# Storing the first-round expert rows to DRAM and gathering them back by index, in a two-layer graph network kernel

## The diff under test

The rows of the eight first rounds are no longer placed by products. VectorE copies each round's `BY` to one of four buffers, SyncE stores it to an array in DRAM (1025 rows; the last holds zeros), and GpSimd, when all eight stores have landed, gathers five blocks of 125 rows by an index computed on VectorE (nodes of a further round point at the zero row). VectorE scales the gathered rows by `G` and adds them to `X`, after the low part of the ninth round and ahead of what it does for the tenth. Further rounds keep their placement. The load of `Wkv1` now waits for these adds, and the loads of further experts' weights are issued between the stores.

```diff
@@ -168,6 +170,10 @@
         zf = sb("zf", [1, 2])
         zt = sb("zt", [128, 1])
         iz = sb("iz", [1, 1], I32)
+
+        gidx = sb("gidx", [128, NT], U32)
+        gint, gnum = sb("gint", [128, 2, NT], I32), sb("gnum", [128, 4, NT])
+        y_dram = nc.dram_tensor("y_dram", (1025, 512), F32, kind="Internal").ap()
         arena = (nc.sbuf_base + 63) // 64 * 64
         sb("slab", [128, 48320 + 16])
         AR = nc.alloc_sbuf_tensor_at("AR", [128, 48320], F32, offset=arena)
@@ -273,7 +279,9 @@
         d_e1 = [sem("d_e1_%d" % i) for i in range(4)]
         d_e2 = [sem("d_e2_%d" % i) for i in range(4)]
         d_wh = [sem("d_wh%d" % i) for i in range(4)]
-        d_out = sem("d_out")
+        d_out, d_zero, d_back = sem("d_out"), sem("d_zero"), sem("d_back")
+        d_rows = [sem("d_rows%d" % q) for q in range(4)]
+        gidx_ready, x_gath = sem("gidx_ready"), sem("x_gath")
         pool_const, pool_mix, pool_c, pool_xl, pool_xs, pool_wl = (
             sem("pool_" + n) for n in ("const", "mix", "c", "xl", "xs", "wl"))
         pe_full = [sem("pe_full%d" % i) for i in range(4)]
@@ -330,6 +338,8 @@
         XS = ar(0, 4, 768)
         h1 = [ar(3072 + 512 * q, 4, 128) for q in range(2)]
         yh, yl = ([fr("y%s%d" % (x, q), oZ + 1024 * q + 512 * i, 512) for q in range(2)] for i, x in enumerate("hl"))
+        ybuf = [ar(29776 + 512 * q, 512) for q in range(4)]
+        GT = ar(35920, NT, 512, p=P)
         krow = ar(oZ + 2560, N)
         MT, fbh, fbl = (fr(n, oZ + o, w, p=8) for n, o, w in (("MT", 3200, N), ("fbh", 3832, 512), ("fbl", 4344, 512)))
         BH, BY = PS[:, 3072:3584], PS[:, 3584:4096]
@@ -728,9 +738,9 @@
 
             def back(r, last=False):
 
-                pe.wait_ge(pt_ready, r + 1)
-                for y, ready in ((yh, yh_ready), (yl, yl_ready)):
-                    pe.wait_ge(ready, r + 1)
+                pe.wait_ge(pt_ready, r - 7)
+                for y, ready, n in ((yh, yh_ready, r - 7), (yl, yl_ready, r + 1)):
+                    pe.wait_ge(ready, n)
                     for c in range(NT):
                         ins = te.matmul(PS[0:P, 512 * c:512 * c + 512], PTx[r % 2][:, cols(c)], y[r % 2][:, :],
                                         start=False, stop=False, skip_group_check=True)
@@ -749,14 +759,20 @@
                     had = dict(pe.have)
                     te.wait_ge(by_full, r)
                     te.sem_inc(by_full, left)
-                    back(r - 1, True)
+                    if i:
+                        back(r - 1, True)
+                    else:
+                        for c in range(NT):
+                            te.matmul(PS[0:P, 512 * c:512 * c + 512], zer[0:P, 0:P], zer[0:P, :], start=False, stop=False,
+                                      skip_group_check=True).then_inc(rows_done, 1)
                     for _ in range(11):
                         te.matmul(BH[0:P, :], zer[0:P, 0:P], zer[0:P, :], start=True, stop=True)
                     pe.have = had
                 with te.Else():
                     had = dict(pe.have)
                     up(r, te.value_load(imore[0:1, 1, i:i + 1], min_val=0, max_val=N))
-                    back(r - 1)
+                    if i:
+                        back(r - 1)
                     down(r)
                     if i < MORE - 1:
                         more(i + 1)
@@ -780,8 +796,6 @@
                 down(e)
                 if e < 6:
                     begin.append(te.value_load(ioff[0:1, e + 2:e + 3], min_val=0, max_val=N))
-                if e:
-                    back(e - 1)
             pe.wait_ge(more_ready, 1)
             more(0)
             psum.free = [[], [], [], [(h1_ready, ROUNDS), (yl_ready, ROUNDS)]]
@@ -1570,21 +1584,33 @@
 
 
             def sel_turned(r, base):
-                if r > 1:
-                    dv.wait_ge(back_done, r - 1)
+                if r > 9:
+                    dv.wait_ge(back_done, r - 9)
                 ve.tensor_scalar(PTx[r % 2][:, :], krow, base, pcol[:, 0:1], ALU.subtract, ALU.is_equal).then_inc(pt_ready, 1)
 
             def low(r):
-                dv.wait_ge(yh_ready, r + 1)
+                dv.wait_ge(yh_ready, r - 7)
                 ve.tensor_tensor(yl[r % 2][:, :], BY, f32(yh[r % 2][:, :]), ALU.subtract).then_inc(yl_ready, 1)
 
             flag = ctx.enter_context(ve.register("more_dve"))
+
+            def from_dram():
+
+                for c in range(NT):
+                    dv.wait_ge(d_back, 16 * NT)
+                    ve.scalar_tensor_tensor(out=X[0:P, c, :], in0=GT[:, c, :], scalar=sc[0:P, 2, c:c + 1],
+                                            in1=X[0:P, c, :], op0=ALU.mult, op1=ALU.add).then_inc(x_gath, 1)
 
             def more(i):
                 r, left = 8 + i, MORE - i
                 ve.reg_load(flag, imore[0:1, 0, i:i + 1])
                 with ve.If_lt(flag, 1):
-                    ve.wait_ge(pt_ready, r)
+                    if i == 0:
+                        had = dict(dv.have)
+                        from_dram()
+                        dv.have = had
+                    if i:
+                        ve.wait_ge(pt_ready, i)
                     ve.sem_inc(pt_ready, left)
                     ve.wait_ge(yl_ready, r)
                     ve.sem_inc(yl_ready, left)
@@ -1592,20 +1618,46 @@
                     had = dict(dv.have)
                     sel_turned(r, mkey[:, i:i + 1])
                     low(r)
+                    if i == 0:
+                        from_dram()
                     if i < MORE - 1:
                         more(i + 1)
                     dv.have = had
 
+            def rows_in_dram():
+
+                i, e = gint[0:P, 0, :], gint[0:P, 1, :]
+                ef, place, first, q = (gnum[0:P, k, :] for k in range(4))
+                k = key[0:P, :]
+                t = step(ve.tensor_copy(i, k))
+                dv.wait_ge(*t)
+                t = step(ve.tensor_scalar(e, i, 10, None, ALU.arith_shift_right))
+                dv.wait_ge(*t)
+                t = step(ve.tensor_copy(ef, e))
+                dv.wait_ge(*t)
+                ve.scalar_tensor_tensor(out=q, in0=ef, scalar=-896.0, in1=k, op0=ALU.mult, op1=ALU.add)
+                t = step(ve.scalar_tensor_tensor(out=place, in0=ef, scalar=-1024.0, in1=k, op0=ALU.mult, op1=ALU.add))
+                dv.wait_ge(*t)
+                t = step(ve.tensor_scalar(first, place, 128.0, None, ALU.is_lt))
+                dv.wait_ge(*t)
+                t = step(ve.scalar_tensor_tensor(out=q, in0=q, scalar=1024.0, in1=first, op0=ALU.subtract, op1=ALU.mult))
+                dv.wait_ge(*t)
+                ve.tensor_scalar(gidx[0:P, :], q, 1024.0, None, ALU.add).then_inc(gidx_ready, 1)
+
             for e in range(8):
-                sel_turned(e, 1024.0 * e)
-                low(e)
+                if e > 3:
+                    dv.wait_ge(d_rows[e % 4], 16 * (e // 4))
+                dv.wait_ge(by_full, e + 1)
+                ve.tensor_copy(ybuf[e % 4], BY).then_inc(yl_ready, 1)
                 if e == 0:
                     further()
+                    rows_in_dram()
+            dv.wait_ge(*top)
             more(0)
 
 
-            dv.wait_ge(*top)
-            for c in range(NT):
+            for c in range(NT):
+                dv.wait_ge(x_gath, c + 1)
                 dv.wait_ge(rows_done, c + 1)
                 ve.scalar_tensor_tensor(out=X[0:P, c, :], in0=PS[0:P, 512 * c:512 * c + 512], scalar=sc[0:P, 2, c:c + 1],
                                         in1=X[0:P, c, :], op0=ALU.mult, op1=ALU.add).then_inc(x_ffn, 1)
@@ -2050,8 +2102,8 @@
 
             def high(r):
                 ac.wait_ge(by_full, r + 1)
-                if r > 1:
-                    ac.wait_ge(back_done, r - 1)
+                if r > 9:
+                    ac.wait_ge(back_done, r - 9)
                 copy(yh[r % 2][:, :], BY).then_inc(yh_ready, 1)
 
             flag = ctx.enter_context(se.register("more_act"))
@@ -2062,7 +2114,8 @@
                 with se.If_lt(flag, 1):
                     se.wait_ge(h1_ready, r)
                     se.sem_inc(h1_ready, left)
-                    se.wait_ge(yh_ready, r)
+                    if i:
+                        se.wait_ge(yh_ready, i)
                     se.sem_inc(yh_ready, left)
                 with se.Else():
                     had = dict(ac.have)
@@ -2077,7 +2130,6 @@
             for e in range(8):
                 if e < 7:
                     relu(e + 1, fb1[:, e + 1, :])
-                high(e)
             ac.wait_ge(more_ready, 1)
             more(0)
 
@@ -2323,6 +2375,15 @@
             po.wait_ge(lg_full, NT)
             po.wait_ge(pool_xl, NT)
             ge.memset(XS[:, :, N:768], 0.0).then_inc(pool_xs, 1)
+
+
+            po.wait_ge(gidx_ready, 1)
+            for q in range(4):
+                po.wait_ge(d_rows[q], 32)
+            po.wait_ge(d_zero, 16)
+            for c in range(NT):
```

(37 more changed lines are left out.)

## What the kernel has to compute

```python
logits = xt @ Wr + br
probs = softmax(logits)
G, idx = max(probs, -1), argmax(probs, -1)
h1 = relu(einsum('nh,ehf->nef', xt, W1) + b1)      # 8 experts, 512 -> 512
eo = einsum('nef,efh->neh', h1, W2) + b2           # 512 -> 512
x = x + G[:, None] * take_along_axis(eo, idx[:, None, None], 1)[:, 0]
```

## The kernel as it stood

| | |
|---|---|
| median of three runs | 1030.66 us (1029.73 to 1030.75) |
| profiled execution, own time | 1029.13 us |
| its span in the trace | 1027.3 us |
| mean granted TensorE clock | 0.977 |
| TensorE busy | 964.6 us (94%) |
| VectorE, ScalarE, GpSimd busy | 550.4, 399.3, 92.2 us |
| DMA | 121.48 MB, mean 118 GB/s |

### Profiler output for the unedited kernel

How to read it: one execution, slowest core, us unless ns; L and a number is a source line. 1 busy time by engine, 2 the same in 40 slices (tenths; PEclk the granted TensorE clock), 3 DMA queues, 4 the chain that set the end, 5 groups by cost and what they waited for, 6 DMA issues and landing times. The chain is left out here.

```text
span 1027.3 us, 12415 instructions
## 1 busy us (share of the span) xinstructions
PE 964.6 (94%) x4741; PEld 618.0 (60%) x4741; DVE 550.4 (54%) x1167; ACT 399.3 (39%) x668; POOL 92.2 (9%) x83
## 2 busy tenths in 40 slices
PE   4889888899999999999999899989999899999998
PEld 1345443285454494478776555989997644545665
DVE  6688887632247511442211772498777533657561
ACT  4568676221102210111221342368875553422340
POOL 0000000000020203100000000133431000022000
PEclk9899999899999999999999999999999899999999
DMA  9898979750000102063771200412102100220001
GB/s 323 330 369 328 313 305 374 280 211 1 1 20 1 51 10 75 0 225 110 247 299 41 88 1 10 161 42 82 42 2 92 73 1 3 85 82 1 1 1 50
DMA packets 50761, 121.48 MB, mean 118 GB/s; under 512 B 4482, under 2 KB 18564, under 8 KB 50686
## 3 DMA queue, kind: packets, MB, share of 16 engines
q1 hardware_dynamic: 50158, 119.36, 32.0%
q10 hardware_dynamic: 528, 1.05, 0.3%
HBM read 119.12 MB, written 1.28 MB: 117 GB/s over the span
## 5 line engine op out<-in xcount | busy, mean ns | idle before, releaser
L390 PE MATMUL PS<-AR 128*125 128x512 f32 (+9 forms) x1490 | 420.8, 439 | 6.8 <-issue 1.9
L390 PEld LDWEIGHTS PS<-AR 128*128 128x128 f32 (+3 forms) x1490 | 226.2, 192 | 176.8 <-issue 170.5
L423 PE MATMUL PS<-AR 128*32 128x512 f32 x576 | 89.7, 644 | 27.4 <-DMA AR<-in_basis 22.4
L1866 ACT ACTIVATE AR<-PS 128x500 f32<-128x500 f32 (+6 forms) x73 | 41.8, 577 | 168.9 <-PE PS L390 81.1
L1869 ACT ACTIVATE AR<-iota,AR 125x625 f16<-125x625 f16 x119 | 86.2, 811 | 34.1 <-PE PS L476 34.0
L423 PEld LDWEIGHTS PS<-AR 128*32 128x32 f32 x576 | 20.1, 114 | 84.3 <-issue 48.7
L1246 DVE TENSOR_SCALAR AR<-iota,AR 125x625 f16<-125x625 f16 x165 | 60.5, 444 | 17.6 <-PE PS L476 17.6
L474 PE MATMUL PS<-AR 125*125 125x512 f16 (+9 forms) x425 | 61.5, 302 | 3.2 <-issue 2.8
L474 PEld LDWEIGHTS PS<-AR 125*125 125x125 f16 x425 | 46.2, 142 | 21.7 <-issue 12.1
L2340 POOL TENSOR_TENSOR whl<-AR,whh 128x512 fp32r<-128x512 f32 x32 | 47.3, 1498 | 90.3 <-ACT whh L1866 90.3
L1727 DVE TENSOR_TENSOR HMl<-AR,HMh 128x626 fp32r<-128x626 f32 x64 | 50.6, 830 | 4.3 <-ACT HMh L1866 4.3
(11 more groups left out here) (292 smaller groups left out, 1445.3 us busy)
## 6 DMA issues: line engine op xcount, KB each, us to landing
AR<-in_basis SPq DMA_DIRECT2D x80, 768.0 KB, 7.9
AR<-in_L_ffn_W SPq DMA_DIRECT2D x20, 1024.0 KB, 7.5
AR<-in_L_gnn_Wh SPq DMA_DIRECT2D x8, 512.0 KB, 3.9
AR<-in_L_gnn_Wh SPq DMA_DIRECT2D x16, 256.0 KB, 4.4
AR<-in_L_mix_W_qkv SPq DMA_DIRECT2D x1, 3072.0 KB, 11.5
AR<-in_L_gnn_root SPq DMA_DIRECT2D x2, 1024.0 KB, 15.0
AR<-in_WkvT SPq DMA_DIRECT2D x1, 2048.0 KB, 12.0
AR<-in_L_gnn_W SPq DMA_DIRECT2D x1, 2048.0 KB, 8.5
```

Of the source, the lines that this page charges most:

```text
L390: ins = te.matmul(o, l, r, start=start and i == 0, stop=stop and i == len(pairs) - 1)
L423: ins = te.matmul(CB[32 * j:32 * j + 32, :], Am[:, l, m, 16 * (n % 2):16 * (n % 2) + 32], ring[:, at // 3, at % 3, :], start=m == quarter[ ...
L1866: return se.activation(o, i, ACT.Copy, scale=scale)
```

## A guess before measuring

The prediction took TensorE to bound the expert rounds: 18.6 us of placements removed, less some 1.6 us for the relu, made 17.0 us, less 1.5 us delay a gain of 15.5 us. Forecast 1015.2 us, range 1011.5 to 1021.5.

## Measured

Change in run time: -1.5%.

| | before | after |
|---|---|---|
| median of four runs | 1030.7 us (1029.73 to 1031.78) | 1015.15 us (1012.87 to 1017.55) |
| ratio of the times | | 0.9848, 95% interval 0.9822 to 0.9874 |
| profiled execution, own time | 1029.13 us | 1016.0 us |
| its span | 1027.3 us | 1014.2 us |

The kernel became 15.6 us faster (the interval, times 1030.7 us, gives 13.0 to 18.3 us). Two lines of the page after, with busy time, share and instructions of each engine: TensorE has 80 products fewer than before, which is eight placements of ten. The last line is that of the page before.

What follows compares the result with a forecast made beforehand.

Steps and rivals of the forecast that it cites:

- Eight placements: In the expert rounds: eight of ten placements, ten TensorE products each, go at 2.33 us apiece, saving 18.6 us.
- The relu of the ninth round: Between the ninth round's up and down products: TensorE now waits for the relu, giving back some 1.6 us.
- Five gathers: After the last store, ending near 534 us: gathers at 1.5 us each, plus 2 us, land near 543.5 us.
- the adds just hidden: Before the last placement: five VectorE adds of 0.75 us end near 547.3 us, ahead of its start near 548.5.
- 1.5 us taken off as delay: At the last placement: allowance of 1.5 us off the gain, since no row timed an indirect transfer.
- what a load of its size had told: Last store before the gathers: timed from a 252 KB load landing in 3.1 us; copy and store end near 534.
- Stores ride with the loads: In the rounds: stores go with expert loads issued three rounds ahead, with no stall seen.
- The sum: Whole kernel: a predicted gain of 15.5 us, from 17.0 us net less 1.5 us of delay.

## Looking back

### Why the prediction was right

The main cause is TensorE's time for eight of the ten placements. Seven sets of ten products of nearly the same shape (125 rows, for the 128 of a placement), put back into the changed kernel with everything else kept, brought it to 1030.83 us, 1.0019 of the kernel before (0.9997 to 1.004), and lengthened the stretch from the first load of weights issued in the rounds to the last placement from 66.32 to 80.36 us. Add to these 14.04 us the two waits that the sets cover, 0.94 and 1.06 us, and one of the seven costs 2.29 us.

- **Eight placements, 2.33 us each, 18.6 us.** Right. The price was read as the distance of two evictions with a placement between them less that of two without; the first seven rounds after the change are 7.0 us apart, as that reading says.
- **The relu of the ninth round comes bare, 1.6 us.** Right in kind: the placement that stood between this round's two products had hidden it, and without it TensorE waited 1.23 us.
- **Not seen: the eighth round's second product.** It follows the seventh's with no other product between them, and both use one PSUM bank; TensorE waited 0.94 us for the copy out of it. The placement used to cover this: with a set of products put back there, the line of that product shows no wait.
- **Five gathers at 1.5 us each and 2 us more, the adds just hidden, and 1.5 us taken off as delay because no row timed a gather.** The wait named, that of the last placement for the adds, came; its 1.5 us were an allowance, not a sum. GpSimd took 1.5 us for each gather, as estimated, but the last landed 5.5 us after its issue and the adds began 11.7 us after the first issue (537.05 to 548.77 us), not 9.5. The last store cost what a load of its size had told: 3.2 us from the end of the copy to the first gather, 2.1 of them for the store to land. That TensorE lost only 1.1 us to gathers and adds was shown by leaving them out: the stretch went from 66.32 to 65.26 us. The term was sized well by luck: TensorE's own work, with its two other bare waits, ended nearly as late as the adds.
- **Stores ride with the loads without a stall.** Right: no wait of TensorE for weights shows in the rounds, though the stores behind a load took 7.9 to 10.1 us to land.

The sum was 15.5 us and the medians differ by 15.6 us; in the traces the rounds gave 14.8 us, so part of the agreement is luck. The missed 0.94 us was nearly made up by the relu and the delay, each 0.4 us smaller than priced. A further 0.6 us was lost that these three waits do not show, 0.5 of it in the eighth and ninth rounds: they got 1.12 and 3.23 us shorter, where the placements less the waits there make 1.39 and 3.43; why stays open. Nor are the medians known to a microsecond: the kernel before, run again thirteen times each beside two groups of experiments, had medians of 1029.69 and 1028.45 us, which is 14.5 and 13.3 us above the 1015.15 of the changed kernel. The chain of waits runs for 19.6 us through copy, store, gathers and adds; 1.1 us of that could be gained by leaving gathers and adds out.

One more thing stays open. In the profile of the changed kernel the rounds began 2.1 us later than in that of the kernel before, and in those of the four experiments 2.0 to 2.9 us later. The delay is there already at the load of weights issued 15 to 17 us ahead (467.60 us before, 469.67 after, 471.21 to 472.13 in the experiments), ahead of every store, gather and product that the change touches; the experiments then gain 1.6 us, as the clock did not fall to 0.50 there, as it did in the other two. In the changed kernel TensorE waited 27.2 us for the loads of the basis arrays in this part, before 22.4 us; but the run without gathers, with 23.4 us, began later still, so these waits alone do not account for it. There is one profile of the kernel before. The medians differ by 15.6 us, about what the rounds and the stretch behind them gave (14.8 and 0.4 us), which speaks against a lasting loss of 2 us, but the interval of 13.0 to 18.3 us does not exclude it. Whether it is chance was not tried.

The Trainium skill, page "Perfetto Trace Analysis", section "DMA Instruction — SWDGE (GPSIMD)", says that the profile's end of a transfer issued by GpSimd is the end of writing descriptors, not of the data. This trace agrees: a gather keeps GpSimd busy for 1.21 us and lands 4.1 to 5.5 us after its issue.

### What to carry to other kernels

Price repeated work on the bounding engine by two neighbouring repeats, one with it and one without; then list every wait that the work used to cover, for each comes back bare when it goes (here 0.94 and 1.23 us), and what the new path makes the engine wait (1.1 us), against 18.6 us taken out. The share of a new path in the chain of waits is not what its removal gives: the engine right behind it sets that (19.6 us in the chain, 1.1 us to gain). When work is put back to test its price, give it the full number of rows: seven sets with 8 rows took 5.75 us more than with 125 rows (86.11 against 80.36 us), 0.38 us in each round, the rest in two rounds in which the granted clock fell.

### What the runs showed of the hardware

- Ten products 125x512 with 8 rows, between products of 128 rows, made TensorE's weight loads idle 0.76 us on the way in and 0.37 us on the way back (with 125 rows 0.24 us and none); a round took 9.70 us, against 9.32 us with 125 rows.
- Right behind such a set the granted clock fell to 0.50 (1.2 GHz) for some 3 us in 4 of 15 cases, with TensorE busy before and during it: behind the kernel's own ten 8-row products in two of six profiles, behind two of the seven sets put back, and behind neither of two sets put only where TensorE waits. It stayed at 1.00 behind the nine placements in the rounds of the kernel before and the seven sets of 125 rows. One fall cost 1.6 us: a round took 11.3 us for 9.70, and from the load ahead of the rounds to the first one in them it was 16.8 us with the fall and 15.1 us without. Why it comes was not tried.
- A gather of 125 rows of 2 KB took 1.5 us of GpSimd from one issue to the next (1.7 us behind the first), and 4.1 to 5.5 us from issue to landing.
- A 256 KB store issued right behind 2 MB of loads took 7.9 to 10.1 us to land, and 2.1 us with none issued just ahead of it.
